# A fused attention and expert layer in float32 on one core: score tiles 0 and 2 in one piece, tile 1 and tile 3 in pieces of their own

## The chip, the core and the metric

One Trainium2 chip, one of its cores. The metric is the device time of the whole kernel in microseconds, as the median over runs.

## The reference

Two post-norm layers over x of shape (4, 512, 128), in float32:

```python
q = jnp.einsum('qdh,bcd->bhcq', Q, x) * sq          # 16 heads of 64
k = jnp.einsum('qdh,bcd->bhcq', K, x) * sq
v = jnp.einsum('vdh,bcd->bhcv', V, x) * sv
att = jnp.einsum('bhcq,bhCq->bhcC', q, k) / d_query
att = jnp.where(causal, att, -jnp.inf)
p = jax.nn.softmax(att, axis=-1)
y = jnp.einsum('bhcC,bhCv->bhcv', p, v)
z = jnp.einsum('dvh,bhcv->bcd', W, y) * (math.sqrt(d_embed / d_value) / num_heads)
x = _layernorm(x + z)
# ffn: top 2 of 8 experts a row, the sum of gate * (relu(x W1) W2)
x = _layernorm(x + ffn(x))
```

## The kernel before

The kernel writes out the instructions of each engine by hand, with semaphores between them. Its attention part has 32 slots, one for each pair of heads of a batch (4 batches, 8 pairs). Slot s makes the scores of pair s, the q and k of pair s + 1, the products with v (`values`) of pair s - 2, the transposes of y and the share of z of pair s - 3, and one tile of v for later. The expert part follows.

Values that need more than the precision of one pass are held as a high and a low part, and a product is made in three passes (high x high, high x low, low x high). High parts are written by ScalarE (`high`), low parts by VectorE (`low`: source less high part). For the probabilities ScalarE and GpSimd do this.

A pair's scores are 512 rows in four causal tiles of 128 rows; tile q has (q + 1) x 128 columns. The two heads of the pair are two products on separate halves of the array's rows, each into a PSUM bank of its own. The tiles are made in three pieces, `PIECE`: tiles 0 and 1 in one pair of banks, tile 2, tile 3. The pieces take turns in two pairs of banks, so that piece g has to wait until piece g - 2 is used up.

The causal mask of the first piece is added by TensorE: four small products (`half_b`) for each tile, eight a slot. VectorE then takes the row maxima out of PSUM with `tensor_reduce`, and ScalarE reads the scores there for the exponent; the bank is free after that. For the pieces in `DVE_MASKED` VectorE adds the mask itself in one operation for each head (`tensor_tensor_reduce`, shown as CUSTOM_DVE_ANT_0, with a short read-out of the maximum behind it): it writes the masked, negated scores to `p` in SBUF, and the bank is free.

`p` holds the probabilities of a head in 1280 columns, tile 0 first (`Q_AT`). The high parts are written by ScalarE for tiles 0 and 1 (`high_01`) and for tile 2 (`high_2`), and by GpSimd for tile 3. GpSimd makes the low parts: `low_01` for both heads at once, and `low_23` for one head, over tiles 2 and 3. Behind each `low_23` a DMA of SP's queue transposes that head's high and low parts to `p_t` (`turn`), which `values` reads by `pt_block`. High and low parts stand in two buffers each (n % 2).

TensorE's order in a slot is: `scores(s, 0)`, the q projection, `values(s - 2, 0)`, `scores(s, 1)`, the transposes of y, the k projection, `scores(s, 2)`, `values(s - 2, 1)`, `z_product(s - 3)`, v's tile. VectorE's is: `maxima(s, 0)`, v's low part, q's low part, the normalisation `norm(s - 2, 0)`, `maxima(s, 1)`, y's low part, `maxima(s, 2)`, k's low part, `norm(s - 2, 1)`. ScalarE's: q's high part, `exps(s, 0)`, y's high part, `high_01`, `exps(s, 1)`, k's high part, `exps(s, 2)`, `high_2`, v's high part. GpSimd's: `low_23(s - 1, 0)`, `low_23(s - 1, 1)`, now and then parts of a layer norm or of a weight, `low_01(s)`.

The projections of q and k, the transposes of y and v's tiles use the banks m0 and m1 in turns (`free_bank`): a use waits for the low part of the use two before it, the last reader of the bank. So the k projection waits for q's low part, y's transposes for v's, v's tile for k's. In slots 5, 13 and 21 a small product (`bound`) stands ahead of the k projection and waits for the normalisation. In slots 4, 12 and 20 the next batch's x is transposed behind the third piece.

## Time and profile before

| what | value |
|---|---|
| median of 3 runs | 403.04 us |
| lowest and highest | 402.7 and 403.61 us |
| the profiled execution | 403.28 us, its span 401.4 us |
| TensorE busy: products; weight loads | 383.6 us (96%); 293.4 us (73%) |
| VectorE, ScalarE, GpSimd busy | 331.5 us (83%), 292.6 us (73%), 306.0 us (76%) |
| granted TensorE clock, mean share | 0.994 |
| DMA on the mean | 143 GB/s |

Products are pipelined: a product's duration holds its way through the array, so the start of the next one, and the weight loads, tell more than its end. Busy shares are means over stages; what bounds a slot is read from that slot. In rows of the profile PE is TensorE, PEld its weight loads, DVE VectorE, ACT ScalarE, POOL GpSimd. A release in brackets names what ended the idle time before an instruction.

### The profile page before, as it was taken

The numbers are of one execution on the slowest core, as the hardware profiler recorded it, in microseconds if no ns is written. First come the engines' busy times: TensorE is split into PE (matmuls) and PEld (weight loads), VectorE is DVE, ScalarE is ACT, GpSimd is POOL, SyncE is SP. The second block draws the span as 40 slices with busy tenths as digits, with TensorE's granted clock in tenths as the row PEclk, the third lists the DMA queues.
The fourth block names the chain that finished last, engine by engine and source line by source line (L and its number), as shares of the span: only waits on it lengthen the run. The fifth ranks groups of instructions, "written<-read, shape, count | busy, mean of one in ns | idle before, by whom it ended". The sixth has DMA issues, their size and how long they took to land.

```text
span 401.4 us, 11229 instructions
## 1 busy us (share of the span) xinstructions
PE 383.6 (96%) x4062; PEld 293.4 (73%) x4062; DVE 331.5 (83%) x943; ACT 292.6 (73%) x557; POOL 306.0 (76%) x298
## 2 busy tenths in 40 slices
PE   7899999999999999999999999999899999999992
PEld 6666677777777777777777777677587888888882
DVE  2698898888899898889989888988849768788774
ACT  2598888898988888998888989889853444444440
POOL 3268768887777779997789998889897528778684
PEclk9999999999999999999999999999999999999997
DMA  7919988999886999997889999798996222242420
GB/s 180 240 32 168 185 144 123 149 170 169 169 150 131 145 162 165 143 182 135 145 138 174 160 173 149 149 194 168 201 177 183 79 78 82 91 117 84 120 93 26
DMA packets 178710, 57.42 MB, mean 143 GB/s; under 512 B 167040, under 2 KB 174208, under 8 KB 178464
## 3 DMA queue, kind: packets, MB, share of 16 engines
q1 hardware_dynamic: 178512, 56.12, 74.6%
q10 hardware_dynamic: 144, 0.59, 0.6%
q8 instruction: 33, 0.54, 0.6%
q14 instruction: 21, 0.17, 0.1%
HBM read 13.64 MB, written 1.11 MB: 37 GB/s over the span
## 4 chain that ended last, share of the span: by engine, by line
PE 53%; POOL 16%; DVE 10%; DMA 8%; ACT 7%; issue 5%; SPq 0%; DVEq 0%; POOLq 0%; ACTq 0%
PE ps_s L372 16%; PE ps_m L372 13%; PE ps_s L1189 9%; POOL ph L519 8%; DMA p_t<-ph 5%; ACT p L701 4%; DVE p L905 4%; PE ps_z L372 3%; PE ps_y L1219 3%; POOL ph L515 2%; PE ps_y L1221 2%; PE ps_y L1220 2%; POOL ph L506 2%; PE ps_m L1229 2%; DVE top_raw L909 2%
## 5 line engine op out<-in xcount | busy, mean ns | idle before, releaser
L519 POOL TENSOR_TENSOR ph<-p,ph 128x896 f16<-128x896 f32 x64 | 121.6, 1900 | 21.9 <-ACT ph L715 15.9
L1189 PE MATMUL ps_s<-kt,qt 64*128 64x128 f32 (+3 forms) x768 | 87.1, 345 | 1.9 <-ACT p L701 0.9
L701 ACT ACTIVATE p<-p,top 128x512 f32<-128x512 f32 (+1 forms) x128 | 78.4, 662 | 13.6 <-DVE top L913 13.5
L803 ACT ACTIVATE qt<-ps_s 128x512 fp32r<-128x512 f32 x64 | 38.2, 597 | 52.4 <-PE ps_s L372 52.2
L1189 PEld LDWEIGHTS ps_s<-kt,qt 64*128 64x128 f32 x768 | 54.9, 185 | 28.6 <-issue 12.0
L905 DVE CUSTOM_DVE_ANT_0 p<-ps_s,mask 128x512 f32<-128x512 f32 (+1 forms) x128 | 74.2, 617 | 0.4 <-PE ps_s L1189 0.2
L1219 PEld LDWEIGHTS ps_y<-v,p_t 128*128 128x128 f16 x640 | 57.3, 97 | 18.9 <-issue 15.4
L1219 PE MATMUL ps_y<-v,p_t 128*128 128x66 f16 x640 | 64.7, 195 | 0.5 <-DMA p_t<-ph 0.2
L1220 PE MATMUL ps_y<-v,p_t 128*128 128x64 f16 x640 | 64.2, 192 | 0.0
L1221 PE MATMUL ps_y<-v,p_t 128*128 128x66 f16 x640 | 64.0, 193 | 0.0
L1041 DVE SCALAR_TENSOR_TENSOR kt<-ps_s,qt 128x512 fp32r<-128x512 f32 x64 | 44.0, 687 | 18.1 <-ACT qt L803 16.5
L1220 PEld LDWEIGHTS ps_y<-v,p_t 128*128 128x128 f16 x640 | 58.1, 98 | 0.1
L1221 PEld LDWEIGHTS ps_y<-v,p_t 128*128 128x128 f16 x640 | 58.1, 97 | 0.0
L506 POOL TENSOR_TENSOR ph<-p,ph 128x768 f16<-128x768 f32 x32 | 53.1, 1658 | 5.8 <-ACT ph L710 5.6
L372 PE MATMUL ps_s<-xh,w 128*128 128x512 f32 x192 | 54.9, 394 | 0.3 <-POOL xh L529 0.3
L568 POOL TENSOR_TENSOR acc<-acc,part_out 128x512 f32<-128x512 f32 x26 | 33.6, 1292 | 21.7 <-DVE part_out L978 21.7
L515 POOL CAST ph<-p 128x512 f16<-128x512 f32 x64 | 39.0, 609 | 14.3 <-ACT p L701 13.9
L909 DVE TENSOR_REDUCE top_raw<-ps_s 128x2 f32<-128x256 f32 x64 | 32.7, 553 | 20.6 <-PE ps_s L1197 20.4
L701 ACT ACTIVATE p<-ps_s,top 128x256 f32<-128x256 f32 (+1 forms) x128 | 43.2, 430 | 0.5 <-DVE top L913 0.5
L372 PEld LDWEIGHTS ps_s<-xh,w 128*128 128x128 f32 x192 | 35.8, 188 | 9.0 <-POOL xh L529 0.8
L925 DVE SCALAR_TENSOR_TENSOR y<-ps_y,v_size,r_sum 128x256 f32<-128x256 f32 x64 | 31.0, 484 | 2.3
L372 PE MATMUL ps_m<-xt,wq 128*128 128x512 f32 x96 | 31.0, 431 | 0.0
(184 smaller groups left out, 802.1 us busy)
## 6 DMA issues: line engine op xcount, KB each, us to landing
c_row<-c_rows SPq DMA_DIRECT2D x32, 256.0 KB, 3.2
x<-in_L_attn_x_dram SPq DMA_DIRECT2D x4, 256.0 KB, 6.3
p_t<-ph SPq DMA_TRANSPOSE x64, 5.7
w_first<-in_L_ffn_W_dram SPq DMA_DIRECT2D x6, 128.0 KB, 3.9
out_dram<-x SPq DMA_DIRECT2D x3, 256.0 KB, 2.5
q_raw<-in_L_attn_Q_dram ACTq DMA_DIRECT2D x1, 512.0 KB, 5.8
k_raw<-in_L_attn_K_dram SPq DMA_DIRECT2D x1, 512.0 KB, 7.4
v_raw<-in_L_attn_V_dram SPq DMA_DIRECT2D x1, 512.0 KB, 5.5
```

Of the source, the lines that this page charges most:

```text
L372: last = nc.tensor.matmul(dst, w_parts[a], m_parts[b], start=start and k == 0, stop=stop and k == 2)
L506: pool.tensor_tensor(ph[:, n % 2, :, 1, cols], p[:, n % 2, :, cols], ph[:, n % 2, :, 0, cols], ALU.subtract).then_inc(lo_01, 1)
L515: pool.tensor_copy(ph[:, n % 2, h, 0, last], p[:, n % 2, h, last]).then_inc(hi_3, 1)
L519: pool.tensor_tensor(ph[:, n % 2, h, 1, cols], p[:, n % 2, h, cols], ph[:, n % 2, h, 0, cols], ALU.subtract).then_inc(lo_23, 1)
L701: nc.scalar.activation(dst, src, ACT.Exp, bias=top[:, n % 2, q, h:h + 1], scale=scale).then_inc(exp_done, 1)
L905: nc.vector.tensor_tensor_reduce(p[:, n % 2, h, Q_AT[q]:Q_AT[q] + w], src[:, h, :], mask[:, T - w:], -1.0, 3e38, ALU.add, ALU.min, top_raw ...
L909: nc.vector.tensor_reduce(top_raw[:, n % 2, q, :, 0], src, AX.X, ALU.max, negate=True).then_inc(max_raw, 1)
L1041: nc.vector.scalar_tensor_tensor(out=hid_lo[i % HID_RING], in0=up_bank[i % UP_RING], scalar=0.0, in1=hid_hi[i % HID_RING], op0=ALU.max, op ...
L1189: ins = nc.tensor.matmul(banks[h][:, S_AT[q]:S_AT[q] + w], qt[rows[h], n % 2, a, q * P:w], kt[rows[h], n % 2, c, 0:w], start=i == 0 and q ...
L1219: nc.tensor.matmul(o1, hi, v1[b % 2][:, j, head, :], start=j == 0, stop=False)
L1220: nc.tensor.matmul(o, hi, v2[b % 2][:, j, head, :], start=False, stop=False)
L1221: ins = nc.tensor.matmul(o1, lo, v1[b % 2][:, j, head, :], start=False, stop=j == q)
```

## The change

The pieces become tiles 0 and 2 together (512 columns in a bank), tile 1, tile 3. Whether a tile is masked by VectorE now goes by tile and not by piece: tiles 2 and 3. In the first piece the passes over the wide tile 2 and the narrow tile 0 are written in turns. In `p` and `ph` the tiles stand in the order 0, 2, 1, 3, so that the first high and low part cover tiles 0 and 2 (`A_COLS`), the next high part tile 1 (`B_COLS`). The waits follow: a piece waits for the maxima of the piece two before it, and for the exponents of tile 0 or tile 1 where that piece had one.

```diff
--- before.py
+++ after.py
@@ -38,15 +38,17 @@
 
 
     COLS = 10 * P
-    Q_AT = [0, P, 3 * P, 6 * P]
-
-    PIECE = [(0, 1), (2,), (3,)]
-    S_AT = [0, P, 0, 0]
-
-    DVE_MASKED = (1, 2)
+    Q_AT = [0, 4 * P, P, 6 * P]
+
+
+    PIECE = [(0, 2), (1,), (3,)]
+    S_AT = [3 * P, 0, 0, 0]
+    A_COLS, B_COLS = 4 * P, 6 * P
+
+    DVE_MASKED = (2, 3)
 
     def pt_block(part, q, j):
-        return part * 10 + q * (q + 1) // 2 + j
+        return part * 10 + Q_AT[q] // P + j
 
     UP_RING, HID_RING, LAG = 3, 4, 3
     EXPERTS = B * E
@@ -337,7 +339,7 @@
 
 
         def raw_at(n, k):
-            counts = [2 * len(PIECE[i]) if i in DVE_MASKED else len(PIECE[i]) for i in range(3)]
+            counts = [sum(2 if q in DVE_MASKED else 1 for q in PIECE[i]) for i in range(3)]
             return n * sum(counts) + sum(counts[:k + 1])
 
         def wait_apart(eng, semaphore, value):
@@ -502,7 +504,7 @@
 
                 def low_01(n):
                     pool.wait_ge(hi_01, n + 1)
-                    cols = slice(0, Q_AT[2])
+                    cols = slice(0, A_COLS)
                     pool.tensor_tensor(ph[:, n % 2, :, 1, cols], p[:, n % 2, :, cols], ph[:, n % 2, :, 0, cols],
                                        ALU.subtract).then_inc(lo_01, 1)
 
@@ -511,11 +513,11 @@
                     pool.wait_ge(exp_done, 8 * n + 7 + h)
                     if n >= 2:
                         pool.wait_ge(pt_in[n % 2][h], 16 * (n // 2))
-                    last = slice(Q_AT[3], COLS)
+                    last = slice(B_COLS, COLS)
                     pool.tensor_copy(ph[:, n % 2, h, 0, last], p[:, n % 2, h, last]).then_inc(hi_3, 1)
                     pool.wait_ge(hi_2, n + 1)
                     pool.wait_ge(hi_3, v + 1)
-                    cols = slice(Q_AT[2], COLS)
+                    cols = slice(A_COLS, COLS)
                     pool.tensor_tensor(ph[:, n % 2, h, 1, cols], p[:, n % 2, h, cols], ph[:, n % 2, h, 0, cols],
                                        ALU.subtract).then_inc(lo_23, 1)
 
@@ -696,7 +698,7 @@
                         for h in range(2):
                             dst = p[:, n % 2, h, Q_AT[q]:Q_AT[q] + w]
                             src, scale = ps_s[:, (3 * n + k) % 2, h, S_AT[q]:S_AT[q] + w], 1.0
-                            if k in DVE_MASKED:
+                            if q in DVE_MASKED:
                                 src, scale = dst, -1.0
                             nc.scalar.activation(dst, src, ACT.Exp, bias=top[:, n % 2, q, h:h + 1],
                                                  scale=scale).then_inc(exp_done, 1)
@@ -706,12 +708,12 @@
                         for h in range(2):
                             act.wait_ge(pt_in[n % 2][h], 16 * (n // 2))
                     act.wait_ge(exp_done, 8 * n + 4)
-                    cols = slice(0, Q_AT[2])
+                    cols = slice(0, A_COLS)
                     nc.scalar.activation(ph[:, n % 2, :, 0, cols], p[:, n % 2, :, cols], ACT.Copy).then_inc(hi_01, 1)
 
                 def high_2(n):
                     act.wait_ge(exp_done, 8 * n + 6)
-                    cols = slice(Q_AT[2], Q_AT[3])
+                    cols = slice(A_COLS, B_COLS)
                     nc.scalar.activation(ph[:, n % 2, :, 0, cols], p[:, n % 2, :, cols], ACT.Copy).then_inc(hi_2, 1)
 
                 def split_w(k):
@@ -895,12 +897,14 @@
                     dve.wait_ge(s_filled, 3 * n + k + 1)
                     if n >= 2:
                         dve.wait_ge(exp_done, 8 * n - 8)
-                    if n >= 2 and k in DVE_MASKED:
+                    if n >= 2 and k == 0:
+                        dve.wait_ge(lo_01, n - 1)
+                    elif n >= 2 and k == 2:
                         dve.wait_ge(lo_23, 2 * n - 2)
                     for q in PIECE[k]:
                         w = (q + 1) * P
                         src = ps_s[:, (3 * n + k) % 2, :, S_AT[q]:S_AT[q] + w]
-                        if k in DVE_MASKED:
+                        if q in DVE_MASKED:
                             for h in range(2):
                                 nc.vector.tensor_tensor_reduce(
                                     p[:, n % 2, h, Q_AT[q]:Q_AT[q] + w], src[:, h, :], mask[:, T - w:], -1.0, 3e38,
@@ -908,7 +912,7 @@
                         else:
                             nc.vector.tensor_reduce(top_raw[:, n % 2, q, :, 0], src, AX.X, ALU.max,
                                                     negate=True).then_inc(max_raw, 1)
-                    tiles = slice(PIECE[k][0], PIECE[k][-1] + 1)
+                    tiles = slice(PIECE[k][0], PIECE[k][-1] + 1, 2 if k == 0 else 1)
                     dve.wait_ge(max_raw, raw_at(n, k))
                     nc.vector.tensor_reduce(top[:, n % 2, tiles, :], top_raw[:, n % 2, tiles, :, :], AX.X,
                                             ALU.add).then_inc(max_done, 1)
@@ -1175,21 +1179,24 @@
                         pe.wait_ge(m_low, low_at(("K", 2)))
 
                     n2, k2 = (g - 2) // 3, (g - 2) % 3
-                    if g >= 2 and k2 in DVE_MASKED:
+                    if g >= 2:
                         pe.wait_ge(max_raw, raw_at(n2, k2))
-                    elif g >= 2:
-                        pe.wait_ge(exp_done, 8 * n2 + (4, 6, 8)[k2])
+                    if g >= 2 and k2 < 2:
+                        pe.wait_ge(exp_done, 8 * n2 + (2, 6)[k2])
                     banks = [ps_s[:, g % 2, h, :] for h in range(2)]
                     rows = [slice(h * DQ, (h + 1) * DQ) for h in range(2)]
 
-                    for q in PIECE[k]:
-                        w = (q + 1) * P
-                        for i, (a, c) in enumerate(((0, 0), (0, 1), (1, 0))):
+
+                    for i, (a, c) in enumerate(((0, 0), (0, 1), (1, 0))):
+                        for q in reversed(PIECE[k]):
+                            w = (q + 1) * P
                             for h in range(2):
                                 ins = nc.tensor.matmul(banks[h][:, S_AT[q]:S_AT[q] + w], qt[rows[h], n % 2, a, q * P:w],
-                                                 kt[rows[h], n % 2, c, 0:w], start=i == 0 and q == PIECE[k][0],
-                                                 stop=i == 2 and k in DVE_MASKED, skip_group_check=k == 0)
-                    for q in PIECE[k] if k not in DVE_MASKED else ():
+                                                       kt[rows[h], n % 2, c, 0:w], start=i == 0 and q == PIECE[k][-1],
+                                                       stop=i == 2 and q in DVE_MASKED, skip_group_check=k == 0)
+                    for q in PIECE[k]:
+                        if q in DVE_MASKED:
+                            continue
                         end = S_AT[q] + (q + 1) * P
                         for i in range(2):
                             half = slice(i * DQ, (i + 2) * DQ)
```

On TensorE, the first piece of the slot that starts at 160.69 us in the profile, up to the q projection (ps_s are the score banks, kt and qt the keys and queries, half_b the mask's factors, ps_m the banks m0 and m1). Before:

```order
L1189 MATMUL ps_s<-kt,qt 128x128 [waits max_raw,m_low]
L1189 MATMUL ps_s<-kt,qt 128x128 x5
L1189 MATMUL ps_s<-kt,qt 128x256 x6
L1197 MATMUL ps_s<-half_b 128x64 x2
L1197 MATMUL ps_s<-half_b 128x128 x2
L1197 MATMUL ps_s<-half_b 128x64 x2
L1197 MATMUL ps_s<-half_b 128x128 x2
L372 MATMUL ps_m<-xt,wq 128x512 [waits m_low]
L372 MATMUL ps_m<-xt,wq 128x512 x2
```

Now:

```order
L1194 MATMUL ps_s<-kt,qt 128x384 [waits exp_done,max_raw,m_low]
L1194 MATMUL ps_s<-kt,qt 128x384
L1194 MATMUL ps_s<-kt,qt 128x128 x2
L1194 MATMUL ps_s<-kt,qt 128x384 x2
L1194 MATMUL ps_s<-kt,qt 128x128 x2
L1194 MATMUL ps_s<-kt,qt 128x384 x2
L1194 MATMUL ps_s<-kt,qt 128x128 x2
L1204 MATMUL ps_s<-half_b 128x64 x2
L1204 MATMUL ps_s<-half_b 128x128 x2
L374 MATMUL ps_m<-xt,wq 128x512 [waits m_low]
L374 MATMUL ps_m<-xt,wq 128x512 x2
```

Twelve products of 128 and 256 columns with eight masks have become twelve of 384 and 128 columns in turns with four masks, and the first waits for exponents as well. The second piece and what follows it in the same slot, up to the k projection, before:

```order
L1189 MATMUL ps_s<-kt,qt 128x384 [waits max_raw]
L1189 MATMUL ps_s<-kt,qt 128x384 x5
L1229 MATMUL ps_m<-ident,y 128x128 [waits y_done,m_low]
L1229 MATMUL ps_m<-ident,y 128x128 x3
L372 MATMUL ps_m<-xt,wk 128x512 [waits m_low]
L372 MATMUL ps_m<-xt,wk 128x512 x2
```

Now:

```order
L1194 MATMUL ps_s<-kt,qt 128x256 [waits max_raw]
L1194 MATMUL ps_s<-kt,qt 128x256 x5
L1204 MATMUL ps_s<-half_b 128x64 x2
L1204 MATMUL ps_s<-half_b 128x128 x2
L1236 MATMUL ps_m<-ident,y 128x128 [waits y_done,m_low]
L1236 MATMUL ps_m<-ident,y 128x128 x3
L374 MATMUL ps_m<-xt,wk 128x512 [waits m_low]
L374 MATMUL ps_m<-xt,wk 128x512 x2
```

The 384-column tile has left this place, and tile 1 with its four masks has come to it. On VectorE, from the first maximum of that slot on (ISA is the masking operation or its read-out), before:

```order
L909 TENSOR_REDUCE top_raw<-ps_s 128x2 [waits exp_done,s_filled]
L909 TENSOR_REDUCE top_raw<-ps_s 128x2
L913 TENSOR_REDUCE top<-top_raw 128x4 [waits max_raw]
L864 SCALAR_TENSOR_TENSOR v_0_50<-ps_m,v_scale,v_0_49 128x512 [waits m_high]
L884 TENSOR_TENSOR qt<-ps_m,qt 128x512 [waits m_high]
L920 RECIPROCAL r_sum<-ps_y 128x4 [waits pv_filled]
L925 SCALAR_TENSOR_TENSOR y<-ps_y,v_size,r_sum 128x4x64 [waits m_filled,recip_done]
L905 ISA p,top_raw<-ps_s,mask 128x384 [waits lo_23,exp_done,s_filled]
L905 ISA top_raw 128x1
L905 ISA p,top_raw<-ps_s,mask 128x384
L905 ISA top_raw 128x1
```

Now:

```order
L913 TENSOR_REDUCE top_raw<-ps_s 128x2 [waits lo_01,exp_done,s_filled]
L909 ISA p,top_raw<-ps_s,mask 128x384
L909 ISA top_raw 128x1
L909 ISA p,top_raw<-ps_s,mask 128x384
L909 ISA top_raw 128x1
L917 TENSOR_REDUCE top<-top_raw 128x2x2 [waits max_raw]
L866 SCALAR_TENSOR_TENSOR v_0_50<-ps_m,v_scale,v_0_49 128x512 [waits m_high]
L886 TENSOR_TENSOR qt<-ps_m,qt 128x512 [waits m_high]
L924 RECIPROCAL r_sum<-ps_y 128x4 [waits pv_filled]
L929 SCALAR_TENSOR_TENSOR y<-ps_y,v_size,r_sum 128x4x64 [waits m_filled,recip_done]
L913 TENSOR_REDUCE top_raw<-ps_s 128x2 [waits exp_done,s_filled]
```

The two masking operations over 384 columns now stand ahead of v's and q's low parts (v_ written from ps_m with v_scale, and qt), and the maximum over tile 1 behind the normalisation.

## Rows read from the trace of the kernel before

**Rows 1.** The page, busy time of each engine, share of the span, instructions.
```profile
PE 383.6 (96%) x4062; PEld 293.4 (73%) x4062; DVE 331.5 (83%) x943; ACT 292.6 (73%) x557; POOL 306.0 (76%) x298
```

**Rows 2.** Timeline of PE, one slot: start us, us, engine, line, operation, output<-inputs, count.
```profile
160.69 0.95 PE L1189 MATMUL ps_s<-kt,qt 64*128 64x128 f32 x12
161.49 0.34 PE L1197 MATMUL ps_s<-half_b 64*128 64x64 bf16 x8
161.76 0.97 PE L372 MATMUL ps_m<-xt,wq 128*128 128x512 f32 x3
...
163.56 0.80 PE L1189 MATMUL ps_s<-kt,qt 64*128 64x384 f32 x6
164.30 0.66 PE L1229 MATMUL ps_m<-ident,y 128*128 128x128 f32 x4
...
168.94 0.44 PE L1189 MATMUL ps_s<-kt,qt 64*128 64x128 f32 x4
```

**Rows 3.** Timeline of PEld (weight loads), the same slot.
```profile
160.69 0.75 PEld L1189 LDWEIGHTS ps_s<-kt,qt 64*128 64x128 f32 x12 [0.36 <-DVE kt L884]
...
163.56 0.48 PEld L1189 LDWEIGHTS ps_s<-kt,qt 64*128 64x128 f32 x6
...
164.68 0.53 PEld L372 LDWEIGHTS ps_m<-xt,wk 128*128 128x128 f32 x3
165.58 0.53 PEld L1189 LDWEIGHTS ps_s<-kt,qt 64*128 64x128 f32 x6 [0.36 <-issue]
```

**Rows 4.** Timeline of DVE, the same slot.
```profile
161.88 1.02 DVE L909 TENSOR_REDUCE top_raw<-ps_s 128x2 f32<-128x256 f32 x2 [0.83 <-PE ps_s L1197]
162.93 0.16 DVE L913 TENSOR_REDUCE top<-top_raw 128x4 f32<-128x8 f32 x1
163.01 0.74 DVE L864 SCALAR_TENSOR_TENSOR v<-ps_m,v_scale,v 128x512 f16<-128x512 f32 x1
163.67 0.68 DVE L884 TENSOR_TENSOR qt<-ps_m,qt 128x512 fp32r<-128x512 f32 x1
...
164.88 0.55 DVE L905 CUSTOM_DVE_ANT_0 p<-ps_s,mask 128x384 f32<-128x384 f32 x1
...
165.35 0.55 DVE L905 CUSTOM_DVE_ANT_0 p<-ps_s,mask 128x384 f32<-128x384 f32 x1
...
165.94 0.16 DVE L913 TENSOR_REDUCE top<-top_raw 128x2 f32<-128x4 f32 x1
...
166.63 0.68 DVE L905 CUSTOM_DVE_ANT_0 p<-ps_s,mask 128x512 f32<-128x512 f32 x1
...
168.04 0.68 DVE L884 TENSOR_TENSOR kt<-ps_m,kt 128x512 fp32r<-128x512 f32 x1
```

**Rows 5.** Timelines of DVE and PE at the end of the slot from 177.20.
```profile
185.15 0.68 DVE L884 TENSOR_TENSOR kt<-ps_m,kt 128x512 fp32r<-128x512 f32 x1
...
185.88 0.95 PE L1189 MATMUL ps_s<-kt,qt 64*128 64x128 f32 x12
```

**Rows 6.** Groups by line and shape: count, busy us, mean ns, idle before; a maximum.
```profile
L909 DVE TENSOR_REDUCE top_raw<-ps_s 128x2 f32<-128x256 f32 x32 | 13.6, 424 | 20.6 <-PE ps_s L1197 20.4
```

**Rows 7.** Timeline of ACT, the slot of rows 2.
```profile
166.22 1.11 ACT L701 ACTIVATE p<-p,top 128x384 f32<-128x384 f32 x2
```

**Rows 8.** Groups by line and shape: a low part on POOL.
```profile
L506 POOL TENSOR_TENSOR ph<-p,ph 128x768 f16<-128x768 f32 x32 | 53.1, 1658 | 5.8 <-ACT ph L710 5.6
```

**Rows 9.** Timelines of DVE and PEld in slot 21.
```profile
198.72 0.48 DVE L925 SCALAR_TENSOR_TENSOR y<-ps_y,v_size,r_sum 128x256 f32<-128x256 f32 x1
...
199.54 0.54 PEld L372 LDWEIGHTS ps_m<-xt,wk 128*128 128x128 f32 x3
```

**Rows 10.** Timeline of PE, slot 16: its start, and its first value product.
```profile
152.12 0.95 PE L1189 MATMUL ps_s<-kt,qt 64*128 64x128 f32 x12
...
154.32 0.20 PE L1219 MATMUL ps_y<-v,p_t 128*128 128x66 f16 x1 [0.17 <-DMA p_t<-ph]
```

**Rows 11.** Timeline of ACT, slot 3.
```profile
45.35 0.84 ACT L710 ACTIVATE ph<-p 128x768 f16<-128x768 f32 x1 [0.74 <-DMA p_t<-ph]
```

## The prediction

> **What bounds the kernel now.** I read the busy times first, then the timelines of TensorE and VectorE over one slot of the attention part, then the weight loads in it. TensorE is the busiest engine, VectorE comes next [rows 1]. The attention part is 32 slots, one for each pair of heads of a batch. A plain one is the slot from 160.69 to 168.94, 8.25 us [rows 2]; I give times as +x from its start. TensorE does not pause in it: the score products of tiles 0 and 1 from +0, their masks from +0.80, the q projection from +1.07, tile 2 from +2.87, the transposes of y from +3.61, the weights of the k projection from +3.99, tile 3 from +4.89. Slots 6 to 10, 15, 17, 18, 23 to 25 and 28 look like this: 12 plain ones.
>
> The load rows [rows 3] tell what a pair of products (two heads, on separate halves of the array) costs. Tile 2: three pairs of loads in 0.48 us, of which the last load lasts 0.19, so two gaps of 0.29: the first 0.11 (a load with nothing streaming), the second 0.18 (384 columns streaming). Tile 3 in the same way: 0.34, that is 0.11 and 0.23. Tiles 0 and 1: 0.75 less 0.19 is five gaps of 0.11, for 128 columns and for 256 alike. So a pair costs the longer of its stream and the next load of 0.11: narrow 0.11, 256 columns 0.11, 384 columns 0.17 to 0.18, 512 columns 0.23.
>
> VectorE has work for nearly the whole slot [rows 4]: from +1.19 the two maxima of tiles 0 and 1, at +2.24 their sum, at +2.32 v's low part, at +2.98 q's low part, which ends at +3.66. The k projection goes to the bank that q left, so its first load waits for q's low part: now with 0.33 us to spare (+3.66 to +3.99). How fast such a wait is released: k's low part ended at 185.15 + 0.68 = 185.83, the products that wait for it began at 185.88 [rows 5]: 0.05 us.
>
> **The change on TensorE.** The same number of products, loads and masks; only order and neighbours change. Before: piece 0 took 1.07, piece 1 0.74 (163.56 to 164.30) [rows 2], 1.81 in all. After, piece 0: first load 0.11, then wide 0.17, narrow 0.11, wide 0.17, narrow 0.11, wide 0.17, and the last narrow one's stream alone, 0.05 to 0.07: 0.90. It saves a load only behind the last narrow pair; taking turns does not shorten the others, since behind each narrow pair a load of 0.11 stands in either order. Four masks in place of eight: 0.27 bounds them above, half of it below; much of the 0.27 is the changeover at the end, so 0.19. Piece 0: 1.10 (1.04 to 1.17). Piece 1 (256 columns): 0.11 + 3 x 0.11 and some 0.02, 0.46, plus four masks 0.19: 0.65. Sum 1.75, a saving of 0.06 us a slot. The k projection's load would stand at +3.93.
>
> The Trainium skill, page "TensorE: Matmul & The Clock Gate", section "Part 2: What happens when you issue a matmul", says that TensorE pulls weight loads ahead of products in flight. By that, two loads might hide under one wide stream, and the sum below would be that of the first rival, -2.3 us in place of +2.45. The trace agrees only for one load ahead: the third load of tile 2 stood 0.18 behind the second [rows 3].
>
> **The change on VectorE.** Piece 0 becomes one maximum over 128 columns and two masked passes over 384, in place of maxima over 128 and 256 columns; tile 1's maximum goes behind the normalisation. VectorE's work in a slot is the same, but 0.35 us of it moves ahead of v's and q's low parts. Step by step: the maxima start 0.12 behind the piece's end (161.88 against 161.76), so at +1.22. The 128-column maximum: the row gives 0.42, of which 0.08 overlap the next operation (the pair took 1.05 to the sum), so 0.34 [rows 4, 6]. First masked pass 0.47 (164.88 to 165.35), second with read-out 0.59 (to 165.94), sum 0.08, v's low part 0.66, q's low part 0.68: 2.82 in all, against 2.47 before. q's low part ends at +4.04, the k projection can load at **+4.09**. TensorE is there at +3.93 and waits 0.16: its own saving of 0.06 is gone, and the slot is 0.10 longer. y's transposes wait for v's low part: that ends at 1.22 + 1.48 + 0.74 = +3.44, released +3.49, TensorE comes at +3.55: no wait.
>
> Behind it: tile 3's products at +4.99, its masked pass when they are out, at +6.00 against +5.94 now, k's low part finished by +8.1, and the next slot can start at +8.35. On ScalarE the exponents of tile 2 move ahead of y's high part and those of tile 1 behind it, in place of the reverse; the work of a slot is the same. Now the second piece's exponents end at 166.22 + 1.11, +6.64 [rows 7]; a start of the first ones 0.3 later, partly taken up by ScalarE's wait for y, makes that +6.7 to +6.9. The new wait of the next slot's first products for tile 1's exponents is hidden by 1.4 us. The waits for the p buffer are for work two slots back: nothing.
>
> **GpSimd and the DMA.** Its first low part of a slot has 1024 columns in place of 768, each of the other two 768 in place of 896: 2560 in all, as before. From 1.66 us for 768 [rows 8] the first grows by up to 0.55 and the others shrink by up to 0.28 each. The transposes are issued behind the others, whose start also depends on a high part on ScalarE that is a third shorter: 0.2 to 0.5 us earlier. That helps where TensorE waits for a transpose.
>
> **Sum over the slots.**
> - 12 plain slots: +0.10 each, +1.2.
> - Slots 5, 13, 21 hold a bound product that waits for the normalisation behind q's low part (y's part ends 198.72 + 0.48 = 199.20, k's load is at 199.54) [rows 9]. All of the 0.38 (0.35, and 0.03 from the later start) comes through: +1.1.
> - Slots 11, 14, 19, 22, 27, 29, 30 end on VectorE, k's low part being last [rows 5]. VectorE's work is unchanged, its start 0.03 later: +0.2.
> - Slots 4, 12, 20 (x is turned; v's product waits for k's low part): +0.06 each, +0.2.
> - Slots 16 and 26 wait for a transpose, one with 0.17 idle on TensorE, so that the values start at +2.20 [rows 10], 0.3 later than in a plain slot. With an earlier transpose they become plain ones of the new length: -0.35 for both.
> - The first four and the last: slot 1 has almost no room before k's load, so +0.38; slot 3 hangs on ScalarE waiting 0.74 for a transpose [rows 11], -0.3; the others nothing: +0.1. Bounds -0.6 and +0.8.
>
> Sum +2.45 us. The expert part behind the slots isn't touched. The profiled execution took 403.28 (span 401.4), 0.24 above the median; against its own time that makes 405.7, against the median 405.5.
>
> Unknowns and bounds: the release time. I take 0.05, the only row in which a product was really waiting; the 0.22 between k's low part (168.04 + 0.68) and 168.94 is the upper end, though TensorE was busy there: 12 x 0.17 = +2.0. The masks, +-0.06 in each piece: at the low end piece 0 is 0.06 earlier, and so is q's low part, -0.9 over 15 slots.
>
> **Rivals.**
> 1. *Loads run ahead.* If two loads fit under one wide stream, wide and narrow cost 0.17 + 0.055 and not 0.28: 0.165 less in piece 0. VectorE starts at +1.05, k loads at +3.93, 0.06 earlier than now. Plain slots -0.8 in all, the seven VectorE-bound ones -1.0, the x slots -0.3, 16 and 26 -0.65, 5, 13 and 21 +0.65, first four -0.2: -2.3, **400.7, faster**. It decides as soon as the turns save more than 0.1 us. Against it: in tile 2 and 3 the third load came only when the second product started (0.18 and 0.23 behind the second load), though nothing else kept it. For it: no row shows a narrow load issued under a wide stream. Chance 0.13.
> 2. *The wait is hidden.* If q's low part doesn't arrive behind +3.95 (a quicker start or more overlap on VectorE), TensorE keeps its 0.06: 12 plain ones -0.7, slots 16 and 26 -0.4, the three bound ones +0.7, the rest +0.2: 402.8, no change. VectorE's durations repeat to 0.01 us in all slots, so this needs 0.1 us from the start alone. Chance 0.12.
> 3. *GpSimd is late as well.* In slots with layer norm or weight work it has no gap: its low part, longer by up to 0.55, comes before the next head's part, and that head's transpose leaves 0.3 later. If some six of these wait 0.3 on TensorE, +1.8 more: 407.3. For it: TensorE already waits for transposes that come late [rows 10]; against it: the k wait of 0.16 takes up part of such a wait. Chance 0.10.
>
> My forecast has the remaining 0.65.
>
> **Numbers.** 405.5 us. The range is 402.6 to 407.6: it takes in rival 2, rival 3 and the forecast with either unknown at its end, and leaves out rival 1's centre (0.13) and the upper ends coming together. About 0.2% (0.8 us) is what a measurement of this kernel can tell from no change. Faster by more: rival 1 and a little of 2, 0.14. Within: most of 2 and the low end of the forecast, 0.13. Slower: 0.73.
>
> **What the profile of the changed kernel would show.** In a plain slot: 12 score loads with gaps 0.11 behind narrow and 0.17 behind wide ones (rival 1: less), piece 0 in 1.10; VectorE's q low part ending at +4.04; loads of the k projection at +4.09, with an idle time put down to that q row, summing to 2 to 3 us; period 8.35. Slots 5, 13 and 21 near 9.25 and 9.45. Wrong would be: k loads at +3.93 without a wait, or a period under 8.25. Rival 3 shows in more waits of the value products for transposes than before, and in slots of GpSimd's extra work.

## The result, and the profile after

| | before | after |
|---|---|---|
| median of 16 runs each | 403.22 us | 405.5 us |
| lowest and highest | 402.45 and 404.86 us | 403.75 and 410.08 us |
| the profiled execution, its span | 403.28, 401.4 us | 404.12, 402.3 us |
| its mean granted TensorE clock | 0.994 | 0.996 |

The ratio of after to before is 1.0047, with an interval of 1.0028 to 1.0065: slower by about half a percent. It leaves out the execution of 410.08, the only slow one of the 16 (over 1.5% above the fastest); without it the median of after is 405.25. The profiled execution of after lies 1.4 us under its median; the section on why comes back to that.

The page of after, busy time of each engine, which answers to [rows 1], and two groups with their idle time before them:

```profile
PE 385.1 (96%) x4062; PEld 298.1 (74%) x4062; DVE 331.0 (82%) x943; ACT 293.1 (73%) x557; POOL 306.7 (76%) x298
...
L508 POOL TENSOR_TENSOR ph<-p,ph 128x1024 f16<-128x1024 f32 x32 | 68.8, 2150 | 16.9 <-ACT ph L712 16.9
...
L1226 PE MATMUL ps_y<-v,p_t 128*128 128x66 f16 x640 | 64.7, 195 | 0.0
```

GpSimd's first low part is now 1024 columns in 2.15 us (1.66 for 768 before [rows 8]). The value products show no idle time left, where before one of them waited for a transpose [rows 10]. Of their weight loads ten waited for a transpose before (total us, times, longest), and none does in after:

```profile
PEld ps_y L1219 <- DMA p_t<-ph: 3.4, 10, 0.6
```

TensorE in after, the slot that answers to [rows 2], from 161.42 to 169.77 us:

```profile
161.42 1.08 PE L1194 MATMUL ps_s<-kt,qt 64*128 64x384 f32 x12
162.34 0.26 PE L1204 MATMUL ps_s<-half_b 64*128 64x64 bf16 x4
162.53 0.96 PE L374 MATMUL ps_m<-xt,wq 128*128 128x512 f32 x3
...
164.33 0.62 PE L1194 MATMUL ps_s<-kt,qt 64*128 64x256 f32 x6
164.79 0.26 PE L1204 MATMUL ps_s<-half_b 64*128 64x64 bf16 x4
164.98 0.66 PE L1236 MATMUL ps_m<-ident,y 128*128 128x128 f32 x4
165.52 0.96 PE L374 MATMUL ps_m<-xt,wk 128*128 128x512 f32 x3
166.42 0.96 PE L1194 MATMUL ps_s<-kt,qt 64*128 64x512 f32 x6
...
169.77 1.08 PE L1194 MATMUL ps_s<-kt,qt 64*128 64x384 f32 x12
```

Its weight loads, as in [rows 3]:

```profile
161.42 0.87 PEld L1194 LDWEIGHTS ps_s<-kt,qt 64*128 64x128 f32 x12 [0.36 <-DVE kt L886]
...
162.53 0.53 PEld L374 LDWEIGHTS ps_m<-xt,wq 128*128 128x128 f32 x3
...
164.98 0.42 PEld L1236 LDWEIGHTS ps_m<-ident,y 128*128 128x128 f32 x4
165.52 0.53 PEld L374 LDWEIGHTS ps_m<-xt,wk 128*128 128x128 f32 x3
```

VectorE in it, as in [rows 4]:

```profile
162.64 0.42 DVE L913 TENSOR_REDUCE top_raw<-ps_s 128x2 f32<-128x256 f32 x1 [0.88 <-PE ps_s L1204]
162.99 0.55 DVE L909 CUSTOM_DVE_ANT_0 p<-ps_s,mask 128x384 f32<-128x384 f32 x1
...
164.13 0.74 DVE L866 SCALAR_TENSOR_TENSOR v<-ps_m,v_scale,v 128x512 f16<-128x512 f32 x1
164.79 0.68 DVE L886 TENSOR_TENSOR qt<-ps_m,qt 128x512 fp32r<-128x512 f32 x1
```

The first piece takes 1.11 (162.53 less 161.42). q's low part ends at 164.79 + 0.68 = 165.47, +4.05, and the k projection loads at 165.52, +4.10. Between the first load of y's transposes and k's load lie 0.54 us (164.98 to 165.52), where 0.38 lay before (164.30 to 164.68): TensorE waits 0.16. The timeline prints no idle time on this load (in slot 3 alone it does, 0.17 us); it has to be read from the starts, or from the group rows of k's weight loads, which sum all idle time, short or long (they name a releaser for the longer ones only). Before, and in after:

```profile
L372 PEld LDWEIGHTS ps_m<-xt,wk 128*128 128x128 f32 x96 | 15.7, 190 | 2.6 <-DVE v L864 0.7 <-DVE qt L884 0.5
```

```profile
L374 PEld LDWEIGHTS ps_m<-xt,wk 128*128 128x128 f32 x96 | 15.7, 188 | 4.8 <-DVE v L866 0.9 <-DVE qt L886 0.2
```

The idle time grew by 2.2 us; the prediction looked for a sum of 2 to 3. The period is 8.35, after 8.25. From k's load to the next slot 4.25 us pass (169.77 less 165.52), as the 4.26 before (168.94 less 164.68), and k's low part is ready in time: what the slot gained lies ahead of k's load. ScalarE's 0.74 of waiting in slot 3 [rows 11] is gone.

### The profile page after: what moved, and what is told of

The parts are those of the page before. It is cut to its first block, busy times and chain, and to the rows that moved or that the text cites. A ratio compares the mean times of both kernels' runs of the same rounds, so it can differ in the third digit from the quotient of the medians.

```text
span 402.3 us, 11261 instructions
## 1 busy us (share of the span) xinstructions
PE 385.1 (96%) x4062; PEld 298.1 (74%) x4062; DVE 331.0 (82%) x943; ACT 293.1 (73%) x557; POOL 306.7 (76%) x298
## 3 DMA queue, kind: packets, MB, share of 16 engines
HBM read 13.64 MB, written 1.11 MB: 37 GB/s over the span
## 4 chain that ended last, share of the span: by engine, by line
PE 74%; DVE 14%; ACT 5%; issue 3%; DMA 2%; POOL 2%; SPq 0%; DVEq 0%; POOLq 0%; ACTq 0%
PE ps_m L374 18%; PE ps_s L374 15%; PE ps_s L1194 15%; PE ps_z L374 5%; DVE p L909 4%; PE ps_y L1226 4%; PE ps_y L1228 4%; PE ps_y L1227 3%; PE ps_m L1236 3%; ACT p L703 3%; DVE top_raw L913 2%; DMA k_raw<-in_L_attn_K_dram 2%; DVE qt L886 2%; PE ps_s L1204 1%; DVE yt_lo L886 1%
## 5 line engine op out<-in xcount | busy, mean ns | idle before, releaser
L521 POOL TENSOR_TENSOR ph<-p,ph 128x768 f16<-128x768 f32 x64 | 105.9, 1655 | 17.0 <-ACT ph L717 10.6
L1194 PE MATMUL ps_s<-kt,qt 64*128 64x384 f32 (+3 forms) x768 | 85.2, 340 | 0.7 <-DVE kt L886 0.3
L508 POOL TENSOR_TENSOR ph<-p,ph 128x1024 f16<-128x1024 f32 x32 | 68.8, 2150 | 16.9 <-ACT ph L712 16.9
L1194 PEld LDWEIGHTS ps_s<-kt,qt 64*128 64x128 f32 x768 | 56.8, 185 | 27.4 <-issue 11.4
L913 DVE TENSOR_REDUCE top_raw<-ps_s 128x2 f32<-128x256 f32 x64 | 35.4, 552 | 22.8 <-PE ps_s L1204 22.8
L703 ACT ACTIVATE p<-ps_s,top 128x256 f32<-128x256 f32 (+1 forms) x128 | 46.9, 422 | 4.9 <-DVE top L917 1.9
L712 ACT ACTIVATE ph<-p 128x1024 f16<-128x1024 f32 x32 | 33.9, 1058 | 0.0
```

Source lines behind the costliest of these rows:

```text
L508: pool.tensor_tensor(ph[:, n % 2, :, 1, cols], p[:, n % 2, :, cols], ph[:, n % 2, :, 0, cols], ALU.subtract).then_inc(lo_01, 1)
L521: pool.tensor_tensor(ph[:, n % 2, h, 1, cols], p[:, n % 2, h, cols], ph[:, n % 2, h, 0, cols], ALU.subtract).then_inc(lo_23, 1)
L703: nc.scalar.activation(dst, src, ACT.Exp, bias=top[:, n % 2, q, h:h + 1], scale=scale).then_inc(exp_done, 1)
L913: nc.vector.tensor_reduce(top_raw[:, n % 2, q, :, 0], src, AX.X, ALU.max, negate=True).then_inc(max_raw, 1)
L1194: ins = nc.tensor.matmul(banks[h][:, S_AT[q]:S_AT[q] + w], qt[rows[h], n % 2, a, q * P:w], kt[rows[h], n % 2, c, 0:w], start=i == 0 and q ...
```

## The experiments

Each is compared with the kernel before on the same chip; ratios carry their 95% intervals.

**1. Passes apart.** The changed kernel, with the three passes over tile 2 ahead of those over tile 0:

```diff
-for i, (a, c) in enumerate(((0, 0), (0, 1), (1, 0))):
-    for q in reversed(PIECE[k]):
-        w = (q + 1) * P
+for q in reversed(PIECE[k]):
+    w = (q + 1) * P
+    for i, (a, c) in enumerate(((0, 0), (0, 1), (1, 0))):
```

> The changed kernel with the passes of the first piece no longer in turns: three pairs of 384 columns, then three pairs of 128. Theory (a pair costs the longer of its stream and the next load of 0.11 us, so turns save nothing beyond what the last narrow pair gives in either order): first piece 1.11 us as with turns, loads behind narrow pairs 0.11 apart, k projection's load at +4.10, plain slot 8.37, total the same as the changed kernel, ratio to the kernel before 1.003 to 1.006. Rival (turns hide the narrow weight loads): the first piece is 0.1 to 0.17 longer, all that hangs on it shifts by as much, plain slot 8.5, total 3 to 4 us above the changed kernel, ratio 1.012 or more.

Measured 405.92 us, ratio 1.0073 (1.0052 to 1.0094). Weight loads, one plain slot:

```profile
161.12 0.94 PEld L1194 LDWEIGHTS ps_s<-kt,qt 64*128 64x128 f32 x12 [0.37 <-DVE kt L886]
...
162.23 0.53 PEld L374 LDWEIGHTS ps_m<-xt,wq 128*128 128x128 f32 x3
...
165.23 0.53 PEld L374 LDWEIGHTS ps_m<-xt,wk 128*128 128x128 f32 x3
```

The first piece takes 1.11 again, and k loads at +4.11: taking turns saves nothing against running the wide passes first.

**2. Turns in the kernel before.** The same idea where no masked tile comes ahead of q's low part: tiles 1 and 0 in turns, pieces unchanged:

```diff
-for q in PIECE[k]:
-    w = (q + 1) * P
-    for i, (a, c) in enumerate(((0, 0), (0, 1), (1, 0))):
+for i, (a, c) in enumerate(((0, 0), (0, 1), (1, 0))):
+    for q in reversed(PIECE[k]):
+        w = (q + 1) * P
```

> The kernel before with one thing of the change: in its first piece the passes over tile 1 (256 columns) and tile 0 (128 columns) are written in turns, wide first. Theory: every pair costs one load of 0.11 in either order; the last pair is now the narrow one, so the masks start up to 0.05 earlier (+0.75 in place of +0.80), q's low part ends by as much earlier, TensorE is the bound: plain slot 8.20 to 8.25, total 0 to -1.5 us, ratio 0.996 to 1.000. Rival (turns hide narrow loads): first piece 0.15 shorter, ratio 0.99.

Measured 402.27 us, ratio 0.9982 (0.9966 to 0.9997); once more beside experiments 5 and 6:

> The kernel before with the turns alone, as in the earlier run, for a tighter interval and its clocks: ratio 0.997 to 0.999, clocks mostly 0.993 to 0.997.

There it took 402.16, ratio 0.9972 (0.9955 to 0.9989).

```profile
159.90 0.75 PEld L1189 LDWEIGHTS ps_s<-kt,qt 64*128 64x128 f32 x12 [0.36 <-DVE kt L884]
...
160.91 0.53 PEld L372 LDWEIGHTS ps_m<-xt,wq 128*128 128x128 f32 x3
```

The twelve loads take 0.75 as before [rows 3]. What is saved is 0.06 at the end of the piece (160.91 less 159.90 is 1.01, before 1.07), where the last pair is now narrow. Most slots get shorter by it, plain ones being 8.18 to 8.22; in six (6, 8, 16, 18, 25, 26) the second piece is late, at +2.99 to +3.15, where the value products ahead of it wait for a transpose, so not all of it is kept.

**3. VectorE later, TensorE untouched.** The kernel before, with one more maximum on VectorE (result unused) behind the first ones in four slots, of 128, 256, 384 and 512 columns:

```diff
+EXTRA = {7: 128, 9: 256, 17: 384, 24: 512}
 maxima(s, 0)
+if s in EXTRA:
+    nc.vector.tensor_reduce(at_f[:, 0, 0:1], mask[:, 0:EXTRA[s]], AX.X, ALU.max)
```

> The kernel before with one more VectorE operation (a maximum over the mask, written to a place that nobody reads) behind the first maxima, in four slots that were plain: over 128 columns in slot 7, 256 in slot 9, 384 in slot 17, 512 in slot 24; durations from start to next start about 0.20, 0.34, 0.47, 0.60. Theory (the k projection's load waits for q's low part, released 0.05 behind its end, with TensorE ready at +3.99): q's low part ends at +3.86, 4.00, 4.13, 4.26, and k's load stands at +3.99, 4.05, 4.18, 4.31. Since this adds work, k's low part ends later too and the slots should take 8.28, 8.42, 8.55, 8.68. Rival (the load is held by something else): k's load stays at +3.99 in all four and only the slot's end moves.

VectorE and k's load in the slot with 384 columns, which starts at 160.12:

```profile
162.44 0.54 DVE L989 TENSOR_REDUCE at_f<-mask 128x1 f32<-128x384 f32 x1
162.90 0.74 DVE L865 SCALAR_TENSOR_TENSOR v<-ps_m,v_scale,v 128x512 f16<-128x512 f32 x1
163.56 0.68 DVE L885 TENSOR_TENSOR qt<-ps_m,qt 128x512 fp32r<-128x512 f32 x1
...
164.29 0.53 PEld L373 LDWEIGHTS ps_m<-xt,wk 128*128 128x128 f32 x3
```

q's low part ends at 164.24, k loads at 164.29. Over the four slots k loads at +4.00, +4.04, +4.17 and +4.31, and the periods are 8.27, 8.41, 8.54 and 8.68, as expected to 0.01. One execution took 403.43. So k's load follows q's low part once 0.28 us of room are used up. The period doesn't hang on that wait here: with 384 columns k's load moved by 0.18 and the period by 0.29. The added work also made k's low part late, and the next slot's first load waits for it:

```profile
167.93 0.68 DVE L885 TENSOR_TENSOR kt<-ps_m,kt 128x512 fp32r<-128x512 f32 x1
...
168.66 0.75 PEld L1192 LDWEIGHTS ps_s<-kt,qt 64*128 64x128 f32 x12 [0.45 <-DVE kt L885]
```

It ends at 168.61, 0.05 ahead of that load. In after, which adds no work, it ends at 169.52, 0.25 ahead of the next slot. So this experiment shows the wait of k's load, and that this wait makes after's slot longer is read from after's own starts.

**4. The k projection first.** The changed kernel with k's projection, high and low part ahead of y's on all three engines (slots 3 and later), so that k's bank hangs on v's low part:

```diff
+for use in k_uses(s) if s >= 3 else ():
+    give(use)
 for use in y_uses(s) + z_uses(s) + b_uses(s):
     give(use)
+for use in k_uses(s) if s < 3 else ():
+    give(use)
```

> The changed kernel with k's projection, high and low part ahead of the transposes, high and low part of y from slot 3 on, on TensorE, ScalarE and VectorE. The k projection then takes the bank that v's tile left (v's low part ends at +3.44) and y's transposes take q's (needed at about +4.45, q's low part ends at +4.05). Theory (the wait for q's low part is what the change lost by): no wait at either, k's load at +3.56, plain slot 8.19 to 8.25, and the slots that ended on k's low part or waited for the bound product lose that as well; total 4 to 6 us below the changed kernel, ratio to the kernel before 0.987 to 0.995. Rival (the slot is held by VectorE's total work or by TensorE's own work of 8.35): plain slot stays at 8.35 or more, ratio 1.003 or above; then y's low part would be late for z's product.

A miss: 407.28 us, ratio 1.0099 (1.0079 to 1.012). The wait itself went: k loads at +3.56. Plain slots became 8.29, not 8.19 to 8.25. The share of z now waits for y's low part, slots with a bound product grew to 9.69 (slots 13, 21), and slots 11, 14, 19, 22, 27 and 30 by 0.15 to 0.55 over after. Waits of the weight loads by releaser (total, times, longest):

```profile
PEld ps_z L375 <- DVE yt_lo L889: 2.3, 6, 0.6
PEld ps_y L1231 <- DMA p_t<-ph: 2.1, 6, 0.6
```

In slot 21 `v_size` has moved behind both low parts on VectorE. The second head's value products wait for it, so their first load stands at 203.38 (idle time of the loads 1.59, 0.37 in after):

```profile
201.92 0.68 DVE L889 TENSOR_TENSOR kt<-ps_m,kt 128x512 fp32r<-128x512 f32 x1
202.51 0.68 DVE L889 TENSOR_TENSOR yt_lo<-ps_m,yt_hi 128x512 fp32r<-128x512 f32 x1
203.11 0.15 DVE L877 TENSOR_SCALAR v_size<-ps_y 128x2 f32<-128x2 f32 x1
...
203.38 0.10 PEld L1231 LDWEIGHTS ps_y<-v,p_t 128*128 128x128 f16 x1 [1.59 <-issue]
```

**5. Filling the idle stretch of slot 0.** So far the profiled executions explained 0.9 us, the medians showed 2.3, and the runs of after had lower mean clocks than those of before. TensorE idles 1.77 us in slot 0 of after, 1.36 before. This puts twelve transposes of the identity, results unused, into that stretch of the changed kernel; the changed kernel itself ran beside it:

```diff
 scores(s, 1)
+if s == 0:
+    idle_work(12, ps_y)
```

> The changed kernel with 12 transposes of the identity into a free bank (nobody reads them) behind the second piece of slot 0, where TensorE stands idle for 1.77 us (1.36 in the kernel before). Observed so far: most executions of the changed kernel have a mean granted clock of 0.982 to 0.991, most of the kernel before 0.993 to 0.997; those with 0.995 or 0.996 took 403.8 to 404.1. Theory A (that longer gap is where TensorE falls back to 1.2 GHz for a while in those executions): with the gap filled most executions show 0.995 or more, median 404.0, ratio 1.002 to 1.003, and nothing else moves. Theory B (the lower clock comes from elsewhere, such as the short waits in each slot): the clocks stay spread over 0.982 to 0.996 and the ratio stays at 1.005 to 1.007.

> The changed kernel as it is, for the spread of its granted clock on the chip of its neighbours here. Expected as in its own measurement: mean granted clocks from 0.982 to 0.996 with the middle near 0.990, ratio 1.003 to 1.007. If all clocks are at 0.995 here, the lower clock belongs to a chip and not to the kernel, and the ratio should be 1.002 to 1.003.

The same edit on experiment 2's kernel:

> The kernel before with turns of 256 and 128 columns in its first piece, and the same 12 transposes in slot 0. Both theories: the piece is 0.05 shorter, plain slot 8.19, about -0.8 us. Theory A: the few executions with a mean clock of 0.992 or less go away, ratio 0.995 to 0.998. Theory B: the same spread as without the transposes, ratio 0.997 to 0.999.

| kernel, 12 executions each | median us | ratio | with a mean clock of 0.992 or less |
|---|---|---|---|
| after | 405.87 | 1.0063 (1.0041 to 1.0085) | 7, down to 0.982 |
| after, filled | 404.26 | 1.002 (1.0005 to 1.0035) | 1, at 0.989 |
| turns in before | 402.16 | 0.9972 (0.9955 to 0.9989) | 0 |
| turns in before, filled | 401.84 | 0.9962 (0.9947 to 0.9977) | 1, at 0.992 |

The kernel before took 403.24 in 35 executions, 8 of them at 0.992 or less. The added products gave 1.6 us back. The profiled execution of the filled kernel takes 27.01 us from slot 0 to slot 3, the unfilled one's 27.03 (without a fall), so they shorten nothing in the schedule. The bound of 0.992 fits the profiled executions: ten without a fall have means of 0.993 to 0.997, the four with one 0.977 to 0.992. None reaches 1, since all end on half clock for their last 2 to 5 us.

**6. A longer or a filled stretch in the kernel before** (another chip, on which before took 404.26 us, 9 of 23 executions at or under 0.992). The first has a 512-column maximum on VectorE in slot 0, the second the transposes of experiment 5:

```diff
 maxima(s, 0)
+if s == 0:
+    nc.vector.tensor_reduce(at_f[:, 0, 0:1], mask[:, 0:T], AX.X, ALU.max)
```

> The kernel before with one more maximum of VectorE (512 columns of the mask, result unused) in slot 0 alone, ahead of the low part that v_bound hangs on. Its row should be near 0.6 us, so that TensorE's idle stretch ahead of the first v_bound product grows from 1.36 to about 1.95 us, and slot 0 by up to 0.6 us. Theory A (the longer idle stretch in slot 0 is what lowers the mean granted clock in many executions of the changed kernel, 0.982 to 0.992, and takes 1 to 3 us there): here too over half of the executions show a mean clock under 0.993, and the median is 1.5 to 3 us over the kernel before, 404.7 to 406.2. Theory B (the clock goes with something else in the changed kernel, such as its waits of 0.16 us in every slot): the clocks are those of the kernel before, and the median is 0.3 to 0.7 us over it, 403.5 to 403.9.

405.16 us, ratio 1.0025 (1.0005 to 1.0044); 8 of 12 at or under 0.992. That is 0.9 us, between what the two theories gave. Part of it is the added operation itself, 0.3 to 0.7 by theory B, so the clock's part is some 0.2 to 0.6, an estimate. Its profiled execution is one with a fall, behind the stretch that ends at 17.40:

```profile
17.40 0.35 PE L1149 MATMUL ps_z<-v_bound,ones 128*128 128x1 f32 x2 [1.93 <-POOL v_bound L501]
```

```profile
17.50:20.00 2.50, 2.50 (x8) 1.67 (x8) 1.51 (x8) 0.69 (x1) 0.00 (x0) 0.59 0.28 89
20.00:22.50 2.50, 2.50 (x17) 2.06 (x17) 2.04 (x5) 2.25 (x4) 0.00 (x0) 0.72 0.00 0
```

In these rows of busy time by stretch the third figure from the end is the granted clock as a share.

> The kernel before with twelve more 128-column transposes of the identity on TensorE in slot 0, in its idle stretch of 1.36 us. Theory A: the few executions of the kernel before with a mean clock of 0.990 to 0.992 and 404 to 405 us go, so the highest time falls, the median falls by 0.1 to 0.4 us, to 402.8 to 403.1. Theory B: same as the kernel before, or up to 0.3 us slower from the added products, 403.2 to 403.5.

403.5 us, ratio 0.9983 (0.9965 to 1.0001), 5 of 12 at or under 0.992 (9 of 23 before): not told apart from the kernel before.

**7. Two more looks at the changed kernel**, for where its clock falls:

> The changed kernel unchanged, for one more profiled execution. Theory A: where its mean clock is under 0.993, the record shows falls to half clock of some 3.4 us each, the first within 3 us of the idle stretch of 1.77 us that ends near 17.3, and the span is 1 to 3 us over 402.3. Theory B: the falls stand elsewhere, such as behind waits of 0.16 us in plain slots. With a mean of 0.994 or more it shows none and tells nothing.

> The same once more: falls of the clock behind slot 0's idle stretch by theory A, elsewhere by theory B, none if the mean is 0.994 or more.

405.26 us with a mean clock of 0.991, and 408.05 with 0.977. Busy time by stretch, the first look and then the second:

```profile
15.33:17.03 1.70, 0.00 (x0) 0.00 (x0) 1.70 (x4) 1.61 (x4) 0.27 (x1) 1.00 1.18 302
17.03:20.44 3.41, 3.34 (x10) 2.34 (x10) 1.67 (x6) 0.71 (x2) 0.00 (x0) 0.50 0.30 95
20.44:30.00 9.56, 8.78 (x69) 6.78 (x70) 8.01 (x21) 9.25 (x19) 6.12 (x5) 1.00 0.05 10
30.00:390.00 360.00, 354.62 (x3856) 273.44 (x3856) 306.95 (x883) 273.85 (x521) 288.60 (x264) 1.00 0.77 146
```

```profile
15.30:17.07 1.77, 0.00 (x1) 0.03 (x1) 1.77 (x5) 1.63 (x4) 0.27 (x1) 1.00 1.16 309
17.07:18.57 1.50, 1.50 (x8) 1.24 (x8) 1.06 (x5) 0.17 (x1) 0.00 (x0) 1.00 0.46 146
18.57:32.23 13.66, 13.66 (x66) 9.57 (x66) 8.56 (x21) 9.88 (x19) 6.62 (x5) 0.50 0.22 43
32.23:390.00 357.77, 352.43 (x3851) 271.79 (x3848) 305.13 (x880) 273.31 (x519) 285.63 (x260) 1.00 0.77 145
```

At the end of the idle stretch (PE busy 0.00) in the first, and 1.5 us behind it in the second, the granted clock falls from its full level to half, 2.4 to 1.2 GHz, once for 3.4 and once for 13.7 us, and from there to 390 it is full. The three passes of the first v projection, in the first look and in the execution profiled at first:

```profile
17.52 1.63 PE L374 MATMUL ps_m<-wv,xt 128*128 128x512 f32 x3
```

```profile
17.52 0.95 PE L374 MATMUL ps_m<-wv,xt 128*128 128x512 f32 x3
```

From slot 0's start to slot 3's the three executions took 27.03 (no fall), 28.52 and 31.38 us: a fall cost 1.5 and 4.4 us. From slot 3's start to slot 31's they took 241.3, 241.2 and 241.2: the rest is the same to 0.1.

## Why the prediction was right

The forecast's case came in, by its mechanism: k's load waits for q's low part, at +4.10 (forecast +4.09), and the plain slot takes 8.35 to 8.39 (8.35). But the agreement of the median with 405.5 is in part luck: the schedule gave less than the +2.45, the clock the rest.

- *TensorE's pieces.* 1.11 against 1.10, y's transposes at +3.56 against +3.55. The prices by pair held. **Rival 1** fell with experiments 1 and 2: turns don't hide a second load. What the Trainium skill, page "TensorE: Matmul & The Clock Gate", section "Part 2: What happens when you issue a matmul", says of loads pulled ahead, the rows again bear out for one load ahead only: the twelve loads take 0.87, which the prices of 0.11 and 0.17 give.
- *VectorE.* q's low part at +4.05 (4.04). **Rival 2** fell, and experiment 3 shows k's load following q's low part in another kernel.
- *The release.* 0.052 to 0.054 in these slots, where 0.05 was taken.
- *GpSimd.* **Rival 3** fell: no value product waits for a transpose, where loads waited 3.4 us in all before.

The sum, by the starts of the slots in the two profiled executions:

| term | forecast us | measured us |
|---|---|---|
| 12 plain slots | +1.2 | +1.37 |
| slots 5, 13, 21 | +1.1 | +0.75 |
| slots 11, 14, 19, 22, 27, 29, 30 | +0.2 | -0.29 |
| slots 4, 12, 20 | +0.2 | +0.12 |
| slots 16, 26 | -0.35 | -0.34 |
| slots 0 to 3 | +0.1 | -0.47 |
| all up to slot 31's start | +2.45 | +1.17 |

(The rows sum to 1.14; slot 0 starts 0.03 later.) Three terms were mis-sized. In slots 13 and 21 k's load did move by 0.39, as forecast, but they grew by 0.18 only. Before, they were 0.2 longer than slot 5 (9.08 against 8.87), since VectorE has extra work ahead of `v_size` there, and the second head's value products wait for `v_size`. In slot 13, before:

```profile
132.66 0.15 DVE L872 TENSOR_SCALAR v_size<-ps_y 128x2 f32<-128x2 f32 x1
...
132.93 0.10 PEld L1219 LDWEIGHTS ps_y<-v,p_t 128*128 128x128 f16 x1 [0.56 <-issue]
```

That is +6.33 for `v_size`, and it stands at +6.37 in after: this wait hardly moved, so 0.2 of k's shift was hidden behind it, and all three slots take 9.25 to 9.27.

The other two terms have one cause in common, which the prediction left out. It took VectorE to be without a gap ahead of q's low part. In slots 1, 2, 27 and 30 it had one, waiting 0.27 to 0.56 us for q's high part from ScalarE, and the two masked passes went into it. VectorE's waits for that (total, times, longest; the longest stands ahead of slot 0), before and in after, and the one in slot 27:

```profile
DVE qt L884 <- ACT qt L686: 2.5, 5, 1.0
```

```profile
DVE qt L886 <- ACT qt L688: 0.9, 1, 0.9
```

```profile
249.07 0.69 DVE L884 TENSOR_TENSOR qt<-ps_m,qt 128x512 fp32r<-128x512 f32 x1 [0.27 <-ACT qt L686]
```

So slot 27, where q's low part ended at +4.02 before and at +4.05 in after, lost 0.33 in place of gaining 0.03, and slot 30 lost 0.13. Slot 1 was put at +0.38 and grew by 0.11: its q low part ends at +4.05 in both. Slot 2 shortened by 0.21; there the third piece's loads had waited 0.98 for exponents, and no longer do. Slot 3 shortened by 0.53, where -0.3 was forecast. No run tried these slots by themselves; this is read from the two traces. Behind slot 31's start 0.3 went the other way, which leaves the span at +0.9; why was not looked into.

The step that was missing is the clock. Slot 0 was put at nothing, and its length did move by only 0.16; but TensorE's idle stretch grew from 1.36 to 1.77 us. The second piece is out 0.23 earlier (15.54 against 15.77), and v_bound's product comes 0.18 later (17.31 against 17.13), since the two masked passes stand on VectorE ahead of wv's low part, on which v_bound hangs. Two executions show the clock falling at the end of that stretch or 1.5 us behind it, and filling it took the median from 405.87 to 404.26. Executions with a mean clock of 0.992 or less were 10 of the first 16 of after, 7 of 12 of its repeat and 5 of 6 in experiment 1, which has the same stretch, but 2 of 6 in experiment 4, which has it too. The share of the clock can only be estimated. By the two spans the schedule cost 0.9 us, by the filled kernel against the kernel before 1.0, by the executions of 0.993 or more beside experiment 5 (404.45 against 403.13) 1.3; the rest of the 2.3 us between the medians, 1.0 to 1.4, is the clock. What stays open is how often a stretch of a given length brings a fall: the kernel before has some too, and filling its stretch on the second chip changed their number little, so there they begin somewhere else as well. The profile of experiment 5's second kernel shows one at 9.48, ahead of slot 0:

```profile
9.48:12.89 3.41, 3.41 (x11) 2.26 (x11) 0.98 (x2) 0.77 (x3) 0.00 (x0) 0.50 0.98 251
```

Nor does every long execution have a low mean clock: one of the kernel before took 405.07 at 0.996, and why stays open too.

## What to carry to other kernels

Work moved ahead on an engine is paid by whoever hangs on the low part behind it: before moving it, read from the starts how much room that waiter has (here 0.33 us less 0.05 of release, against 0.35 moved). Order products so that the last pair before a change of shape is the narrow one; that alone made the kernel before 0.2 to 0.3% faster, and that with the filled stretch, 401.84 us, is the lowest median found (not told apart from 402.16 without it). Before putting the full shift on a slot, look for an idle stretch ahead of the shifted operation: in four slots here most of it went in there. When the medians differ by more than the profiled executions, compare the mean clocks of all executions, and look at TensorE's longest idle stretches.

## What the runs showed of the hardware

- After an idle stretch of 1.77 us on TensorE, early in the kernel, two executions went to half clock, for 3.4 and for 13.7 us; two other profiled executions of the same kernel show no fall there. The waits of 0.16 us in later slots never brought one in any of the profiled executions.
- The wait of 0.16 us of k's first load, behind streaming transposes, is printed by no line of a plain slot's timeline; it shows in the starts and in the idle sum of the loads' group (2.6 to 4.8 us).
- VectorE to TensorE, the release took 0.052 to 0.054 us in every slot of after in which k's load waited for q's low part.
